# Output projection applied ahead of the normalisation, a second set of weight tiles for the last image, and interleaved splits of the first

## What was changed

The output weights are multiplied once by the centring matrix. The output matmul then reads the gated sum itself, right after the variance matmul and into the bank that held the centred sum, and VectorE multiplies its result by the root and adds bias and residual, both in slot 15 (13 in the last image). In the last image odd pairs have weight tiles of their own (`ax2`, `bx2`, `ex2`), in buffers that are free by then, and the exponentials of a pair wait for the numerators of the pair but one before. For the first image the batches 1 to 3 are split inside the first step, between the evacuations of the query and key chunks; the last preparations of VectorE follow them, and GpSimd clears the three value images after the splits. The core of the diff:

```diff
-BESIDE = {... 'rstd': 14, 'norm': 15, 'wo': 16, 'last': 17}
+BESIDE = {... 'rstd': 14, 'norm': 15, 'last': 15}
-ALONE = dict(... exp=2, ... rstd=13, norm=13, wo=14, last=16)
+ALONE = {... 'exp': 1, ... 'rstd': 13, 'norm': 13, 'last': 13}
...
+        ax2, bx2 = xst[:, 0:2 * CHUNK], xst[:, 2 * CHUNK:4 * CHUNK]
+        ex2 = qkT[0:C].rearrange("p n c -> p (n c)")[:, 0:2 * CHUNK]
...
+        def weights_of(times, j):
+            return (ax2, bx2, ex2) if times is ALONE and j % 2 else (ax[:], bx[:], ex[:])
...
 # TensorE
+                if slot == ATT["norms"] and not before(b):
+                    pe.wait_ge(su_dve, WO_DVE)
+                    pe.matmul(SETUP[0:C, 0:C], center, woG[:], start=True, stop=True).then_inc(su_pe, 1)
...
-                j = at(slot, times, "wo", HALF)
-                if j is not None:
-                    for d in range(2):
-                        if d == 0 and final(times, j):
-                            pe.wait_ge(hn_first, 1)
-                        elif d == 1 or not final(times, j):
-                            pe.wait_ge(hn_ready, lnu(b, j) + 1)
-                        pe.matmul(bank[6 + d][0:C, :], woG[:], sq[:, d * CHUNK:(d + 1) * CHUNK],
-                                  start=True, stop=True).then_inc(wo_done, 1)
                 j = at(slot, times, "var", HALF)
...
                         pe.matmul(bank[4 + d][0:C, :], ones[0:C, 0:C], sq[:, d * CHUNK:(d + 1) * CHUNK],
                                   start=True, stop=True).then_inc(var_done, 1)
+                    if j == HALF and not before(b):
+                        pe.wait_ge(wo_folded, 1)
+                    for d in range(2):
+                        pe.matmul(side(OUT, d), woG[:], side(hbuf, d), start=True, stop=True).then_inc(wo_done, 1)
                 j = at(slot, times, "centre", HALF)
...
-                        pe.wait_ge(fin, lnu(b, j))
+                        pe.wait_ge(hn_ready, lnu(b, j))
...
 # ScalarE
                     act.wait_ge(d_ready, unit(b, j) + 1)
-                    if j or before(b):
+                    if times is ALONE and j == 1:
+                        act.wait_ge(stats_done[0], NCH * B)
+                        act.wait_ge(gram, NQ * B)
+                    elif times is ALONE and j:
+                        act.wait_ge(num_ready, unit(b, j) - 1)
+                    elif j or before(b):
                         act.wait_ge(num_ready, unit(b, j))
...
                             evacuate_qk(b0, slot)
+                        if not before(b0) and 1 <= slot + 1 < X_BATCHES:
+                            split_x(b0, slot + 1)
+                            if slot + 2 == X_BATCHES:
+                                act.wait_ge(su_dve, TAPS_DVE)
...
-            for k in range(X_BATCHES):
-                split_x(FIRST[0], k)
-            act.wait_ge(su_dve, TAPS_DVE)
+            split_x(FIRST[0], 0)
+            act.wait_ge(su_dve, LOW_DVE)
...
 # GpSimd
-            pool.wait_ge(su_dve, LOW_DVE)
+            pool.wait_ge(x_split, X_BATCHES)
             for im in (v_a, v_b, v_c):
                 pool.memset(im[:], 0.0).then_inc(zeroed, 1)
...
 # VectorE
+                if slot == ATT["norms"] + 1 and not before(b):
+                    dve.wait_ge(su_pe, 3)
+                    dve.tensor_copy(woG[:], SETUP[0:C, 0:C]).then_inc(wo_folded, 1)
...
-                        dve.wait_ge(wo_done, 2 * lnu(b, j) + 2)
-                        dve.scalar_tensor_tensor(out=xpair(b, j), in0=halves(OUT), scalar=wo_bias, in1=xpair(b, j),
-                                                 op0=ALU.add, op1=ALU.add).then_inc(fin, 1)
...
                         dve.wait_ge(rstd_ready, lnu(b, j) + 1)
+                        dve.wait_ge(wo_done, 2 * lnu(b, j) + 2)
                         dve.tensor_tensor(sq[:], OUT, sq[:], ALU.mult).then_inc(hn_ready, 1)
+                        dve.wait_ge(hn_ready, lnu(b, j) + 1)
+                        dve.scalar_tensor_tensor(out=xpair(b, j), in0=halves(sq[:]), scalar=wo_bias, in1=xpair(b, j),
+                                                 op0=ALU.add, op1=ALU.add).then_inc(fin, 1)
...
+                    if b0 is not None and not before(b0) and slot + 1 < X_BATCHES:
+                        split_x(b0, slot + 1)
+                        if slot + 2 == X_BATCHES:
+                            last_preparations()
...
-            for k in range(1, X_BATCHES):
-                split_x(FIRST[0], k)
```

More of the change, by code:

```diff
@@ L88 @@
 TAP_PARTS = 8
-BESIDE = {'pairs': [9, 18, 24, 30, 36, 44, 51, 60], 'max': 0, 'diff': 1, 'exp': 2, 'scan': 4, 'weigh': 5, 'sums': 6, 'den': 5, 'num': 6, 'y': 8, 'r': 8, 'sigmoid': 9, 'gate': 11, 'centre': 12, 'square': 12, 'var': 13, 'rstd': 14, 'norm': 15, 'wo': 16, 'last': 17}
-ALONE = dict(pairs=[7, 13, 19, 25, 31, 37, 43, 49], max=0, diff=0, exp=2, scan=5, weigh=5, sums=8, den=6, num=8, y=9, r=5,
-             sigmoid=7, gate=10, centre=10, square=11, var=12, rstd=13, norm=13, wo=14, last=16)
+BESIDE = {'pairs': [9, 18, 24, 30, 36, 44, 51, 60], 'max': 0, 'diff': 1, 'exp': 2, 'scan': 4, 'weigh': 5, 'sums': 6, 'den': 5, 'num': 6, 'y': 8, 'r': 8, 'sigmoid': 9, 'gate': 11, 'centre': 12, 'square': 12, 'var': 13, 'rstd': 14, 'norm': 15, 'last': 15}
+ALONE = {'pairs': [7, 13, 19, 25, 31, 37, 43, 49], 'max': 0, 'diff': 0, 'exp': 1, 'scan': 5, 'weigh': 5, 'sums': 8, 'den': 6, 'num': 8, 'y': 9, 'r': 5, 'sigmoid': 7, 'gate': 10, 'centre': 10, 'square': 11, 'var': 12, 'rstd': 13, 'norm': 13, 'last': 13}
 def slots_of(b0, times):
@@ L308, in build @@
         squared, nn_ps = sem("diagonals"), sem("norms")
-        nn_max, amax_sb, composed = sem("amax_step"), sem("amax_copied"), sem("composed")
+        nn_max, amax_sb, composed, wo_folded = sem("amax_step"), sem("amax_copied"), sem("composed"), sem("wo_folded")
         sq_first, ln_first, rstd_first, hn_first, fin_first = (
@@ L464, in build @@
         N_CONST = 2
-        DIAG_DVE, CAST_DVE, LOW_DVE, V_DVE, TAPS_DVE, SETUP_DVE = 5, 11, 12, 17, 19, 21
+        DIAG_DVE, CAST_DVE, LOW_DVE, V_DVE, TAPS_DVE, WO_DVE, SETUP_DVE = 5, 11, 12, 17, 19, 20, 22
         FIRST = [Image(n, n % 2) for n in range(B)]
@@ L983, in recurrence @@
                     if final(times, j):
-                        act.wait_ge(wo_done, 2 * lnu(b, j))
+                        act.wait_ge(fin, lnu(b, j))
                         act.wait_ge(hc_done, 2 * lnu(b, j) + 1)
@@ L1011, in recurrence @@
                 if j is not None:
+                    a_t, b_t, e_t = weights_of(times, j)
                     act.wait_ge(d_ready, unit(b, j) + 1)
-                    if j or before(b):
+                    if times is ALONE and j == 1:
[4 more added lines that the diff above has]
+                    elif j or before(b):
                         act.wait_ge(num_ready, unit(b, j))
-                    act.activation(bx[:], dk[:], ACT.Relu, bias=rw, scale=-1.0)
-                    act.activation(ax[:], dk[:], ACT.Relu, bias=decay).then_inc(excess, 1)
+                    act.activation(b_t, dk[:], ACT.Relu, bias=rw, scale=-1.0)
+                    act.activation(a_t, dk[:], ACT.Relu, bias=decay).then_inc(excess, 1)
                     if times is not ALONE:
-                        act.activation(ex[:], dk[:], ACT.Exp, bias=uc).then_inc(bonus_ready, 1)
+                        act.activation(e_t, dk[:], ACT.Exp, bias=uc).then_inc(bonus_ready, 1)
                     act.wait_ge(excess, unit(b, j) + 1)
-                    act.activation(bx[:], bx[:], ACT.Exp, scale=-1.0)
-                    act.activation(ax[:], ax[:], ACT.Exp, scale=-1.0).then_inc(exps, 1)
+                    act.activation(b_t, b_t, ACT.Exp, scale=-1.0)
+                    act.activation(a_t, a_t, ACT.Exp, scale=-1.0).then_inc(exps, 1)
                     if times is ALONE:
-                        act.activation(ex[:], dk[:], ACT.Exp, bias=uc).then_inc(bonus_ready, 1)
+                        act.activation(e_t, dk[:], ACT.Exp, bias=uc).then_inc(bonus_ready, 1)
             def step(b0, b1, b2, bn):
@@ L1326, in recurrence @@
                     if final(times, j):
-                        for d, ready, done in ((0, rstd_first, hn_first), (1, rstd_ready, hn_ready)):
+                        for d, ready, done, stage in ((0, rstd_first, hn_first, fin_first), (1, rstd_ready, hn_ready, fin)):
                             dve.wait_ge(ready, 1 if d == 0 else lnu(b, j) + 1)
+                            dve.wait_ge(wo_done, 2 * lnu(b, j) + 1 + d)
                             dve.tensor_tensor(side(sq, d), side(OUT, d), side(sq, d), ALU.mult).then_inc(done, 1)
+                            dve.wait_ge(done, 1 if d == 0 else lnu(b, j) + 1)
+                            dve.scalar_tensor_tensor(out=xslot(b, chunk_of(j, d)), in0=side(sq, d), scalar=wo_bias,
+                                                     in1=xslot(b, chunk_of(j, d)), op0=ALU.add, op1=ALU.add).then_inc(stage, 1)
                     else:
                         dve.wait_ge(rstd_ready, lnu(b, j) + 1)
```

(34 more changed lines are left out.)

## The computation

```python
x_bi = 0.5 * (x_fwd + x_bwd)              # two scans over 4096 points
h = jax.nn.sigmoid(r) * x_bi
mu = jnp.mean(h, axis=-1, keepdims=True)  # over the 96 channels
var = jnp.var(h, axis=-1, keepdims=True)
h = (h - mu) * jax.lax.rsqrt(var + LN_EPS) * ln_g + ln_b
out = jnp.einsum('btc,dc->btd', h, Wo)
...
x = x + out
```

## Baseline

| | |
|---|---|
| time, median of 3 runs | 1850.0 us (1849.77 to 1850.64) |
| the profiled execution: time, span | 1850.29 us, 1848.2 us |
| TensorE matmuls busy | 1536.4 us, 83% |
| VectorE busy | 1511.5 us, 82% |
| ScalarE busy | 997.9 us, 54% |
| 740 to 950 us (a stretch of the middle): TensorE, VectorE, ScalarE busy | 185.61, 182.12, 122.69 of 210 us |
| 1650 to 1848.2 us (the end): TensorE, VectorE, ScalarE busy | 88.18, 163.24, 112.01 of 198.2 us |
| mean granted clock, whole run; 740 to 950; 1700 to 1750 | 0.922; 0.94; 0.54 of full speed |

### Its profile

One profiled execution on the slowest core, in us unless ns is written; L12 is line 12 of the kernel. 1 busy time (PEld: TensorE's weight loads), 2 busy tenths in 40 slices (PEclk: granted clock), 3 DMA queues, 4 the chain that ended last, 5 costly groups with the idle time before them and its releaser, 6 DMA issues. The chain is left out here.

```text
span 1848.2 us, 26497 instructions
## 1 busy us (share of the span) xinstructions
PE 1536.4 (83%) x9898; PEld 1012.5 (55%) x9898; DVE 1511.5 (82%) x2085; ACT 997.9 (54%) x1221; POOL 38.1 (2%) x36
## 2 busy tenths in 40 slices
PE   2999988989888988989888988999889898977145
PEld 1975774467644665467644775456744676432011
DVE  6333588987989888988889889897889779888896
ACT  2222454756556654665546654665547565456465
POOL 5000000000000000000000000000000000000000
PEclk9999999999999999999999998999989998987556
DMA  4203021222022120220212120220212120100001
GB/s 112 77 22 101 27 53 36 58 64 78 10 54 76 28 70 24 66 69 22 60 39 78 46 71 9 72 76 10 69 36 58 30 61 10 33 18 17 0 0 34
DMA packets 41074, 86.50 MB, mean 47 GB/s; under 512 B 11856, under 2 KB 18800, under 8 KB 38640
## 3 DMA queue, kind: packets, MB, share of 16 engines
q1 hardware_dynamic: 40944, 84.77, 16.8%
HBM read 36.22 MB, written 12.58 MB: 26 GB/s over the span
## 5 line engine op out<-in xcount | busy, mean ns | idle before, releaser
L659 PE MATMUL banks<-wq_a,x_a 128*128 128x192 f16 (+1 forms) x2376 | 425.7, 250 | 30.9 <-DMA x_c<-low 13.8
L659 PE MATMUL banks<-wq_b,x_b 128*128 128x192 f16 (+1 forms) x2376 | 425.6, 250 | 0.0
L917 ACT ACTIVATE qkT<-banks,pix_mask 128x192 f32<-128x192 f32 (+1 forms) x264 | 108.9, 416 | 389.4 <-PE banks L659 377.1
L659 PEld LDWEIGHTS banks<-wq_a,x_a 128*128 128x128 f16 (+1 forms) x2376 | 239.2, 101 | 62.7 <-issue 52.5
L659 PEld LDWEIGHTS banks<-wq_b,x_b 128*128 128x128 f16 (+1 forms) x2376 | 237.5, 100 | 31.6 <-issue 30.9
L1368 DVE TENSOR_TENSOR_SCAN q_run<-ax,q_run,bx 96x512 f32<-96x512 f32 x128 | 157.2, 1268 | 104.4 <-ACT ax L1021 101.6
L659 PE MATMUL banks<-v_a,a_a 128*96 128x512 f16 x576 | 223.5, 388 | 0.1
L659 PE MATMUL banks<-v_b,a_b 128*96 128x512 f16 x576 | 222.4, 386 | 0.0
L651 PE MATMUL banks<-xs,kvr_scaled 96*96 96x512 f32 x256 | 132.7, 647 | 38.4 <-ACT kv L907 37.8
L1404 DVE TENSOR_TENSOR_SCAN o_run<-cols,o_run,kv 96x512 f32<-96x512 f32 x128 | 157.2, 1268 | 2.3
L1015 ACT ACTIVATE bx<-dk,cols 96x1024 f32<-96x1024 f32 x64 | 73.4, 1146 | 156.8 <-DVE dk L1412 126.5
(11 more groups left out here) (182 smaller groups left out, 2593.4 us busy)
## 6 DMA issues: line engine op xcount, KB each, us to landing
xst<-x SPq DMA_DIRECT2D x56, 384.0 KB, 3.7
xs<-x SPq DMA_DIRECT2D x15, 768.0 KB, 6.7
x_b<-x_a SPq DMA_DIRECT2D x32, 195.0 KB, 2.5
x_c<-low SPq DMA_DIRECT2D x96, 65.0 KB, 2.1
out<-xs SPq DMA_DIRECT2D x8, 768.0 KB, 4.3
out<-xs SPq DMA_DIRECT2D x14, 384.0 KB, 4.0
v_b<-v_a SPq DMA_DIRECT2D x16, 195.0 KB, 2.5
v_c<-low SPq DMA_DIRECT2D x48, 65.0 KB, 2.0
```

Source lines behind the costliest of these rows:

```text
L659: mm = pe.matmul(dst, stationary, moving, start=(i == 0), stop=(i == n - 1))
L917: act.activation(qkT[0:m, i % QRING, :], QBANK[RING_BANK["q", i]][0:m, 0:QK], ACT.Copy, scale=pix_mask[0:m, i:i + 1]).then_inc(qk_evac, 1)
```

## Forecast, written ahead of the run

In the middle TensorE and VectorE, both about 87% busy, hold each other up, neither alone the limit; in the tail VectorE is the path. 1850 less 7 (middle), 8 (head) and 11 (tail): 1824 us, range 1808 to 1838.

## Timing with the edit

Run time stayed within half a per cent, down by 0.42%.

The changed kernel takes 1843.11 us (median of 6 runs, 1841.80 to 1844.18) against 1850.32 us of the kernel before on the same chip (6 runs): a ratio of 0.9958, interval 0.9946 to 0.9971, or 7 us less. 1824 us was forecast, with a range that ended at 1838.

A forecast was written before the change was run, and what follows sets the result against it.

The forecast's parts named there:

- The middle: Seven images beside other work: VectorE runs ahead, TensorE's 2.6 us wait shrinks; about 1 us an image, 7 us in all.
- The head: First image: evacuations alternating with splits, and later clearing, end TensorE's 9.02 us stop; 8 us gained and carried through.
- The tail: Last image alone, VectorE the path: second weight tiles let ScalarE start earlier; about 10 of 15.1 us waiting go.
- The end: Close of the last image: near 1 us gained because the last addition no longer follows a matmul.
- The strongest way to the other side: Product and addition two slots early: VectorE waits 2 us longer in each of 28 pairs, 1887 us; slower given 0.04.

## Review

### Why the prediction was wrong, and where it was right

**What came out, and the main cause.** The change made the kernel 7.2 us faster (1850.3 to 1843.1 us). That is the gain of its two ends less a loss of its central idea: with the output projection's fold alone, and with the first image's splits and the last image's weight tiles and exponentials as before, the kernel took 1857.86 us against 1851.48 us, ratio 1.0036 (1.0022 to 1.0050). By the profiled spans the fold alone added 7.8 us (1848.2 to 1856.0), 4.0 of it in one image and 3.5 in the tail; the two ends, put to it, took 15.9 us off (1856.0 to 1840.1), 9.2 at the head and 7.2 in the tail, with 0.4 us more in the images between. The forecast of 1824 us had put 7 us of gain, and no loss, on the fold. Part by part, of 26 us forecast 8.1 came in the span: at the head 8.4 (8 forecast), in the tail 3.7 (11 forecast), in six images of the middle nothing, while the fifth image, at whose start the loop turns, lost 4.1 (7 forecast as gain for these seven images).

**The middle: wrong.** The step was: VectorE's 5.8 us of waiting for the output matmul are mostly off the path, but VectorE then runs ahead, TensorE's 2.6 us of waiting for the gated sum shrink, and an image gains 1 us. The first half held. The second did not: six of the seven images took 1252.0 us after and 1252.1 us before, and the 2.6 us grew to 3.8. The output matmuls used to stand just behind the image boundary and in the first slots of the next image; moved ahead of it, they let TensorE come earlier to the group norm's matmul, and it waits there 2.4 us for VectorE's aggregate, which had cost no wait. VectorE in turn waits 3.7 us instead of 1.7 for the root. The idle time changed its place: TensorE 22.0 to 24.8 us, VectorE 25.8 to 24.9 us in an image. With the addition put back two slots later, the wait for the aggregate fell to 1.0 us, so 1.4 us of it was the addition ahead of the aggregate; the image still took 212.6 us, and the six together 1250.9 us. Taking work away did help: with the output matmuls cut from 512 to 64 columns (one execution, the rest of the output left out), 5.6 us less for TensorE, the image fell to 209.2 us from 212.0. The two orders that take nothing off either engine gave 0.1 and 1.2 us in six images. That the two engines' waits for each other alone set an image's length is read from these rows; it was not tested by itself.

**The turn of the loop: not in the forecast.** The fifth image took 217.9 us after and 213.8 us before. VectorE is silent for 4.84 us where it branches back, against 1.82 us before, and TensorE stands 7.4 us for the aggregate behind it, where before it stood 5.0 us at the turn with no wait that the profile names. The long silence showed in all six traces of programs with product and addition in one slot (4.65 to 4.96 us) and in neither of the two with the addition two slots later (1.82 and 1.97 us); with the addition put back there the image took 213.8 us again. So the fold's slot for the addition costs these 4 us: that moving it over the turn does it is shown. The traces also show what moved with it. The store of the finished half of an image waits for this addition; with the addition ahead of the turn it is issued 1.2 us before VectorE's branch, in all six traces, and with the addition behind the turn 7.3 and 7.5 us after it. The instructions that VectorE needs after the branch arrive late exactly where that store is under way (numbers in the last part). That the store is what holds them up is likely by this, and not shown: no run moved the store alone.

**The head: right.** The step was: TensorE's stop of 9.02 us ends when ScalarE evacuates between the splits, and 8 us carry through to the end of the first image. The mark at the end of that image moved from 180.59 to 172.15 us, and with the old head it stood at 181.38 again. Which of the head's two edits gave it, the splits between the evacuations or the later clearing, was not separated. The small instruction that had taken 10.37 us takes 0.27 us now that GpSimd clears later. The clearing fell on another one, which took 10.98 us, and no engine waited for it. The Trainium skill, page "SBUF — State Buffer", section "Who interferes with whom", says that a `tensor_scalar` of VectorE in one of its two-port modes and an instruction of GpSimd shut each other out of a port pair for a whole instruction; both rows fit that, though the wait spans three of GpSimd's instructions: each ends just after the last of the three memsets (36.96 after 36.89 us, and 56.71 after 56.64 us). That these two instructions ran in such a mode no row shows.

**The tail: a gain of 11 us was forecast and 3.7 came.** The step was that VectorE is the path there and that its first scans lose about 10 of 15.1 us of waiting. They did: 2.2 us are left. The second weight tiles were even worth more, 12.9 us, seen with the exponentials in their old slot (tail 205.3 us without the tiles, 192.4 with them). What the forecast left out is what ScalarE does with its time: the exponentials had also moved one slot, ahead of the sigmoid that ends the image before, and VectorE stood 5.43 us for that sigmoid. With the old slot put back the tail fell from 198.1 to 192.4 us and the kernel took 1837.25 us, against 1843.72 us on the same chip. The fold, put in alone, took 3.5 us more of the tail: the product stood 6.6 us for 5.7 (1.5 us of it for an output matmul), VectorE stood 1.6 us for the bias matmuls, which now come behind output matmuls, and it was 1.1 us longer busy. The end was put at near 1 us and gave 0.3: from the last gated product to the end of the span it is 12.9 us (1827.2 to 1840.1) after 13.2 (1835.0 to 1848.2), because the product, not the addition, now follows the matmul.

**The strongest way to the other side** was that VectorE waits 2 us longer for the root in each of 28 pairs, 56 us. It does wait longer, by 2.0 us an image of four pairs, and the images did not get longer by it.

### What to carry to other kernels

Here two engines were both near 87% and waited for each other in turn, and moving a dependent operation out of a wait shifted the wait; in such a case ask what each engine's queue meets next, and look for work to remove. When an operation is moved to an earlier slot, list what it now passes in its own engine's queue: five passes of ScalarE that passed one sigmoid cost 5.7 us. When an operation moves over the turn of a loop, list also the transfers that it releases there. Judge the parts of a change one by one: here one part hid in the sum of the others.

### What the runs showed of the hardware

The turn of the loop cost VectorE between 1.8 and 5.0 us here, with no wait that the profile names, and moving one addition over the turn changed it reproducibly: 4.84 us in two executions of the changed kernel. In the trace's DMA records, the first packet of instructions after VectorE's branch starts 1.0 us after it in the kernel before (803.94 and 804.96 us) and in the one with the addition later, and 3.8 us after it in the changed kernel (795.73 and 799.54 us); VectorE goes on 1.9 to 2.2 us after that packet's start. The Trainium skill, page "Runtime: NRT & Kernel Launch", section "Instruction fetch mechanics", says that a taken branch out of the window of prefetched instructions makes the engine wait for a fetch; a pause at the branch, ended by a packet of instructions, agrees with that. Where the packet is late, it comes right behind a store. In the changed kernel the store's 96 packets of 8,192 bytes run from 795.44 to 799.30 us, and the packet of instructions starts at 799.54 us. In all six traces with the long pause the store's last packet ends 3.5 to 3.6 us after the branch, and the packet of instructions starts 0.2 to 0.4 us later; in the two with the short pause the store's packets start more than 8 us after the branch. SyncE's loads of x moved as well: they are issued right behind the store in the changed kernel, and 3.6 and 4.2 us ahead of the branch in the two kernels with the short pause. No run moved the store or the loads alone.
